# The last group's weighted sum on TensorE, and one late projection fewer

**Trace summary.** The page is one execution under the profiler, slowest core; times in us unless marked ns, Lnnn a source line. Parts: engine busy times, 40 slices in busy tenths (PEclk is TensorE's granted clock), DMA queues, the critical chain, the costliest instruction groups (busy, mean ns, idle before and its releaser), DMA issues.

```text
span 305.3 us, 5275 instructions
## 1 busy us (share of the span) xinstructions
PE 282.8 (93%) x1737; PEld 234.4 (77%) x1737; DVE 227.6 (75%) x527; ACT 143.6 (47%) x221; POOL 157.8 (52%) x168
## 2 busy tenths in 40 slices
PE   4699989999997999999999999999999999999940
PEld 4343434447997998888888999999999999999830
DVE  3897999785668997748869695997977779303695
ACT  1894769335735281652463827328322343322331
POOL 4504778887778784778753352342342342333400
PEclk9999999999999999999999999999999999999995
DMA  7999736474598543865432325886229996156392
GB/s 214 424 402 409 283 115 221 176 232 143 165 257 316 198 164 128 264 205 196 145 123 85 109 88 174 292 268 193 75 66 375 396 398 193 37 157 226 109 302 78
DMA packets 39700, 64.13 MB, mean 210 GB/s; under 512 B 4976, under 2 KB 32112, under 8 KB 39536
## 3 DMA queue, kind: packets, MB, share of 16 engines
q1 hardware_dynamic: 29600, 36.15, 36.4%
q0 software_dynamic: 6528, 18.36, 16.2%
q10 hardware_dynamic: 3536, 9.20, 8.6%
HBM read 40.46 MB, written 23.23 MB: 209 GB/s over the span
## 4 chain that ended last, share of the span: by engine, by line
PE 57%; POOL 18%; issue 9%; DVE 7%; DMA 6%; ACT 2%; ACTq 0%; POOLq 0%; DVEq 0%
PE ps L767 52%; POOL x_rows L517 17%; DMA x_rows<-wgu,place 5%; PE ps L861 4%; DMA wgu<-x_in 1%; DVE late L1311 1%; DVE late L1363 1%; DVE late L1301 1%; POOL wgu L506 1%; DVE wgu L1005 1%; ACT wgu L595 1%; PE ps L777 1%; DVE arena L1052 0%; ACT arena L601 0%; DVE late L1313 0%
## 5 line engine op out<-in xcount | busy, mean ns | idle before, releaser
L767 PE MATMUL ps<-arena,wgu 128*128 128x128 f32 (+1 forms) x1024 | 133.6, 288 | 0.0
L767 PEld LDWEIGHTS ps<-arena,wgu 128*128 128x128 f32 x1024 | 126.0, 192 | 3.1
L528 POOL DMA_INDIRECT y_tok<-arena x56 | 59.2, 1057 | 76.2 <-ACT arena L663 56.4
L517 POOL DMA_INDIRECT x_rows<-wgu,place x64 | 73.4, 1148 | 30.3 <-issue 17.1
L767 PE MATMUL ps<-wdn,arena 128*128 128x256 f32 (+1 forms) x288 | 68.1, 380 | 2.2 <-DVE arena L1213 1.7
L1213 DVE TENSOR_TENSOR arena<-arena,ps 128x512 f32<-128x512 f32 x36 | 24.7, 687 | 48.0 <-ACT arena L656 22.9
L767 PEld LDWEIGHTS ps<-wdn,arena 128*128 128x128 f32 x288 | 52.6, 190 | 8.7 <-DVE arena L1213 1.9
L767 PE MATMUL ps<-arena 128*128 128x512 f32 x96 | 43.3, 600 | 1.6 <-DVE arena L1052 1.6
L663 ACT COPY arena<-ps 128x512 f32<-128x512 f32 x26 | 15.2, 585 | 62.3 <-PE ps L767 55.8
L656 ACT ACTIVATE arena<-ps 128x512 f32<-128x512 f32 x36 | 21.6, 599 | 28.3 <-PE ps L767 28.2
L767 PEld LDWEIGHTS ps<-arena 128*128 128x128 f32 x96 | 17.6, 190 | 21.7 <-issue 18.9
(11 more groups left out here) (146 smaller groups left out, 280.7 us busy)
## 6 DMA issues: line engine op xcount, KB each, us to landing
arena<-x_rows SPq DMA_DIRECT2D x72, 136.0 KB, 3.6
wgu<-wgu_in ACTq DMA_DIRECT2D x16, 512.0 KB, 5.7
kv<-y_tok SPq DMA_DIRECT2D x16, 512.0 KB, 5.7
wdn<-wd_in SPq DMA_DIRECT2D x1, 4096.0 KB, 19.4
wgu<-wgu_in SPq DMA_DIRECT2D x2, 2048.0 KB, 26.6
x_rows<-zeros SPq DMA_DIRECT2D x16, 136.0 KB, 1.8
wgu<-x_in SPq DMA_DIRECT2D x4, 512.0 KB, 6.3
arena<-x_in SPq DMA_DIRECT2D x8, 256.0 KB, 4.8
```

The lines of the kernel that those rows point to most:

```text
L517: pool.indirect_dma_start(out=x_rows, in_=x_row[:, t, :], in_offset=None, out_offset=bass.IndirectOffsetOnAxis(ap=place[:, t, s:s + 1], ax ...
L528: pool.indirect_dma_start(out=y_tok, in_=y_at[slot_of(i)][:, j, :], in_offset=None, out_offset=bass.IndirectOffsetOnAxis(ap=send_at[:, i, ...
L767: ins = nc.tensor.matmul(dst, lhsT(c), rhs(c), start=(c == 0), stop=(c == C - 1))
```

**Starting point.**

- median of 3 runs: 308.45 us (306.85 to 308.85)
- the profiled execution: its own time, and its span: 307.08 us, 305.3 us
- busy: PE, DVE, ACT, POOL: 282.8, 227.6, 143.6, 157.8 us
- 284 to 290 us: PE busy, DVE busy, PE clock, DMA share: 6.00, 3.27, 1.00, 0.37
- 290 to 294 us: the same: 4.00, 3.86, 1.00, 0.94
- 294 to 298 us: the same: 0.00, 3.86, 0.93, 1.02
- 298 to 303 us: the same: 0.00, 3.88, 0.50, 0.21
- last instruction of VectorE ends: 302.57 us
- POOL, an affine select on 128x128 f32: 0.284 us

**Reference program.**

```python
xn = layernorm(x)                               # x: (4, 512, 256) f32, 2048 tokens
# s: time-mixed k, v, r; wkv scan over the sequence; projection with Wo
s = einsum('bsd,hd->bsh', sigmoid(r) * wkv_scan(decay, first, k, v), Wo)
# f: mixture of 16 experts, the best 4 of each token
probs = softmax(xn @ w_router.T); top_w, top_e = top_k(probs, 4)
top_w = top_w / sum(abs(top_w))
for e in range(16):
    coeff = sum(where(top_e == e, top_w, 0.0), -1)
    f += coeff[:, None] * ((silu(xn @ w_gate[e]) * (xn @ w_up[e])) @ w_down[e])
out = x + s * silu(f)
```

**Patch.** Projection and gate of group 2 move into the units (`LATE_S` 2 to 3, so five projections are late), with store 2 and load of `x` for group 6 ahead of the `y` loads of groups 5 and 6. The last group's load is issued before store 3 and the load of its `x`. For the last group GpSimd makes eight 128x128 diagonal matrices of the weights (after unit 28's send), TensorE multiplies them with the loaded rows into two PSUM banks, and ScalarE takes the silu from there. `summed(6)` stands in front of all late gates. `DIAG_AT` is 28. Each f32 product on TensorE appears in the trace as two passes.

```diff
+        diag = wgu[:, E // 2].rearrange("p c n -> p (c n)").rearrange("p (j s n) -> p j s n", j=2, s=TOPK)
-        LATE_S = 2
-        LATE_S_BANK = [B_R, B_G + 1, B_G + 2, B_G + 3, B_R, B_G + 1]
+        LATE_S = 3
+        SUM_BANK = [B_XT, B_HT]
+        DIAG_AT = NEED - E // 4
+        LATE_S_BANK = [B_R, B_G + 1, B_G + 2, B_G + 3, B_R]
@@ sync
-            store(1)
-            load_x(1 + RINGS)
+            for m in range(1, 3):
+                store(m)
+                load_x(m + RINGS)
             rows_ready(NEED)
             load_y(5)
             load_y(6)
-            for m in range(2, 4):
-                store(m)
-                load_x(m + RINGS)
...
             for j in range(2):
                 sp.dma_start(y_ring(q)[:, j], y_groups[:, 2 * last + j]).then_inc(y_last_in[j], 16)
+            store(3)
+            load_x(last)
@@ gpsimd
+            def last_coefs():
+                pool.wait_ge(up_psum, DIAG_AT + 1)
+                pool.wait_ge(weights_ready, 1)
+                for j in range(2):
+                    for k in range(TOPK):
+                        ins = pool.tensor_scalar(diag[:, j, k], ident[:, :], coef4[:, T - 2 + j, k:k + 1], None, ALU.mult)
+                ins.then_inc(diag_ready, 1)
             for i in range(FIRST - 2):
                 send(i)
+                if i == DIAG_AT:
+                    last_coefs()
@@ scalar
                 evac_s(n, LATE_S_BANK[n - LATE_S])
-                if n == LATE_S + 3:
+                if n == 4:
                     silu_acc(5)
-                if n == GROUPS - 1:
+                if n == 6:
                     silu_acc(6)
...
+            q = (GROUPS - 1) % RINGS
+            act.wait_ge(out_stored[q], 16 * ring_uses(GROUPS - 1 - RINGS))
             for j in range(2):
-                act.wait_ge(acc_ready, GROUPS + j)
-                a = acc[:, (GROUPS - 1) % RINGS, j * D:(j + 1) * D]
-                nc.scalar.activation(a, a, ACT.Silu).then_inc(silu_ready, 1)
+                act.wait_ge(sum_psum, j + 1)
+                nc.scalar.activation(acc[:, q, j * D:(j + 1) * D], ps[:, SUM_BANK[j], 0:D], ACT.Silu).then_inc(silu_ready, 1)
@@ tensor
+            def sum_last():
+                pe.wait_ge(diag_ready, 1)
+                pe.wait_ge(last_y_ready, 4)
+                q = (GROUPS - 1) % RINGS
+                for j in range(2):
+                    pe.wait_ge(y_last_in[j], 16)
+                    for k in range(TOPK):
+                        ins = nc.tensor.matmul(ps[:, SUM_BANK[j], 0:D], diag[:, j, k], y4[:, k, (2 * q + j) * D:(2 * q + j + 1) * D],
+                                               start=(k == 0), stop=(k == TOPK - 1))
+                    ins.then_inc(sum_psum, 1)
...
                 for n in range(LATE_S, GROUPS):
                     project_out(n, LATE_S_BANK[n - LATE_S])
+                sum_last()
@@ vector
             summed(5)
-            for m in range(LATE_S, 5):
+            summed(6)
+            for m in range(LATE_S, GROUPS - 1):
                 gated(m)
-            summed(6)
-            gated(5)
-            gated(6)
-            dve.wait_ge(out_stored[q], 16 * ring_uses(last - RINGS))
-            def last_tile(j, slots=range(TOPK)):
-                ...
-            last_tile(0)
-            last_tile(1, range(2))
             last_gated(0)
-            last_tile(1, range(2, TOPK))
             last_gated(1)
```

More of the change, by code:

```diff
@@ L221, in rwkv_times_moe @@
         xg_in = [sem(f"xg_in{i}") for i in range(XG)]
+        diag_ready, sum_psum = sem("diag_ready"), sem("sum_psum")
         send_known, pick_step = sem("send_known"), sem("pick_step")
@@ L1375, in last_gated @@
                 V.tensor_tensor(a, a, xre[:, q, j * D:(j + 1) * D], ALU.add).then_inc(res_ready, 1)
-            last_tile(0)
-            last_tile(1, range(2))
             last_gated(0)
-            last_tile(1, range(2, TOPK))
             last_gated(1)
             with dve.If(once_more > 0):
+                dve.sem_inc(acc_ready, 2)
                 for m in AGAIN:
```

**Forecast.** The last group's load was taken to bound the end: landings at 294.7 and 296.2 us, sums to 298.2, activation 0.42, gate 0.87, so 299.6 against 302.57 us. The 3.0 us gain gave 305.6 us, range 302.8 to 308.6.

**After the run.** Change in run time: -0.96%.

| | before | after |
|---|---|---|
| median time | 308.69 us (306.85 to 309.35, 10 runs) | 305.70 us (304.42 to 306.44, 10 runs) |
| the profiled execution: its time, its span | 307.08, 305.3 us | 304.60, 302.8 us |
| last hidden product on VectorE starts | 280.12 us | 281.69 us |
| last vector instruction ends | 302.57 us | 300.16 us |
| from the one to the other | 22.45 us | 18.47 us |

The ratio is 0.9904, with an interval of 0.9883 to 0.9924: about 1% faster. Some executions of either kernel take about 1.3 us longer than the others at a lower granted clock (after: 0.992 to 0.994 against 0.998 to 1.00), and by their times one of the ten before and four of the ten after are of the shorter kind. The shortest times (306.85 and 304.42 us) are 2.43 us apart and the two profiled spans 2.5 us, against 2.99 us between the medians.

A forecast was written before the change was run, and what follows sets the result against it.

The forecast's parts named there:

- The sum's own terms: End of the tail: second sum done at 298.2 us, activation 0.42, gate 0.87, given as 299.6 us against 302.57.
- VectorE no longer sets the end, the gates are done by 294.5 us: VectorE's tail: 1.75 us later, sums 5 and 6 (6.7 us) and gates 3 to 6 (5.3 us) finish by about 294.5 us.
- The load of the last group sets the end: Tail: the last group's rows are sent last, landing near 290.3 us with the shift; their load then bounds the end.
- It lands at 294.7 and 296.2 us: Last group's load: its two parts, 5.6 and 6.6 us before, land at 294.7 and 296.2 us with other traffic moved.
- The load is issued near 290.8 us, as before: Sync queue: last send lands about 290.3 us with the shift, and the last group's load is issued near 290.8 us.
- The projection costs 1.75 us in the units and gives the same back in the tail: TensorE: group 2's projection, moved forward, costs 10.52 / 6 = 1.75 us; the five late ones still end near 293.7 us.
- The eight products with the diagonal on GpSimd: GpSimd in the units: estimated 2.4 us from 0.28 us per 128x128 instruction, fitting its idle 3.49 us per unit.
- The feared fall of TensorE's clock: Wait for the load: if the clock halves and the load takes 5.6 us, sums end at 303.4 us, kernel 310.6 us.

**Why the prediction was right.**

The main cause of the outcome: the last group's sum left VectorE's queue and its load moved ahead of other traffic on the sync queue, both at once; together they cut the time from the last hidden product to the last vector instruction from 22.45 to 18.47 us. Each alone is worth nothing. With the sum on TensorE in the old order of loads the kernel took 308.16 us (ratio 1.0004); with the new order and the sum on VectorE, 308.58 us (1.0033); with both, and the projections as before, 303.97 us (0.9879). In the kernel before, two things were late together: VectorE's queue (its gates lasted until 296.7 us) and the load (landing about 296.1 and 297.6 us). The sum on TensorE does away with the first, the order with the second. A third lies behind them: in the new order the store of the buffer that VectorE's sum overwrites lands only at about 298 us. With the full change but the sum back on VectorE, whose gates are then done at 294.2 us, VectorE stood 4.65 us for this store and the kernel took 309.79 us. TensorE's sum goes to PSUM and need not wait for it; only the first activation still did, off the chain that ended last.

Point by point:

- The forecast was 305.6 us and the measured time 305.70. The forecast end of the last vector instruction was 299.6 us, measured 300.16. So close an agreement of the times is in part luck: in the profiled executions the last vector instruction ended 2.4 us earlier, not 3.0, against 2.99 us between the medians. The sum's own terms give 299.5 us and, from 308.45 us, 305.4. The ratio, 0.9904, lies just inside "within 1%", which had a chance of 0.51; its interval reaches over 1% faster, which had 0.40.
- "VectorE no longer sets the end, the gates are done by 294.5 us": right. The last gate ended at 294.45 us.
- "The load of the last group sets the end": right. With only a quarter of its bytes the tail shrank by 1.78 us and TensorE ran without a gap.
- "It lands at 294.7 and 296.2 us": the sums started at 294.73 and 296.84. The first was right. The second part landed 0.6 us late, 6.0 us after its issue. As the first sum would have kept TensorE until 296.5 us in any case, that costs about 0.35 us; the second sum took 2.01 us instead of 1.76. These two make the 0.6 us between the forecast end and the measured one. The DMA engines were 0.96 busy from 294 to 298 us, with stores behind the load; that they held its second part up is likely and was not tried.
- "The load is issued near 290.8 us, as before": measured 290.42. But the reason that it is no earlier was not weighed. Before, the last send had landed by about 288.5 us and the load waited two more microseconds in the sync queue behind stores and loads that themselves waited for gates. The new order frees these 2 us (the load is issued 0.1 us after the landing), and the third projection in the units, which delays every send, spends 1.8 of them: the last send started at 287.89 us instead of 286.12.
- "The projection costs 1.75 us in the units and gives the same back in the tail": for TensorE this held (1.57 us before the last hidden product, and the projections end at 293.59 us against 293.74), but for the kernel it is a loss, because the end hangs on the load, which is later with the sends, and TensorE had time to spare while the last rows were sent and loaded. With six late projections again and the load still early, the tail was the same (18.59 and 18.47 us), everything before it 1.77 us earlier, and the kernel took 303.97 us. The forecast time held because it had the load shifted by these 1.75 us; that this part of the change is better left out it did not see. With the quarter load, where TensorE sets the end, the tail is 1.90 us shorter with five late projections (16.69 us) than it is with six and the whole load (18.59 us, also with no wait on TensorE): only there is the time given back.
- The eight products with the diagonal on GpSimd were forecast at 2.4 us in all and took 5.2 us (662 ns each), mis-sized by twice. They delayed the next send, which began at 258.81 us with no wait for its rows. TensorE's beat of 5.74 us per unit did not change, so it cost nothing.
- The feared fall of TensorE's clock did not come. The pause was 1.15 us and the granted clock stayed at 1.00. With the sum on TensorE and the load behind other traffic the pauses were 2.92 us (old order, six late projections) and 2.84 us (full change but the load back behind the store), and it stayed there too.

The place in the queue acts in two ways. The sync engine issues in order: with the sum on TensorE and six late projections the load was issued at 288.51 us ahead of two loads of `x` and a store, and at 290.70 us behind them. And the load then lands sooner after its issue: the same bytes took 4.8 and 5.8 us ahead of them, and 5.9 and 6.8 us behind them. The Trainium skill, page "DMA: Bandwidth & Descriptors", section "Queues, rings and completion order", says that each DMA engine takes descriptors in the order of the ring. By that rule a load that the end waits for lands sooner the less is issued ahead of it, and these two runs agree.

**What to carry to other kernels.**

When two or three chains end within a microsecond or two of each other, cutting one may show nothing (here 1.0004 and 1.0033, against 0.9879 for both), and a test of one part alone would have condemned a good part; test the parts in a square: neither, each alone, both. Work moved from the last stage onto the loop of the engine that paces it was paid in full there (1.57 to 1.77 us for one projection): first ask whether the tail has idle time of that engine while a send and a load are under way, for then it belongs in the tail. A load that the end waits for goes first in its queue, but then look at which buffers the stores behind it hold: here a sum in PSUM was what made the late store harmless. And when the chain of waits names a releaser, see when the engine itself came free: a wait that ends at the same moment as the queue costs nothing.

**What was not expected of the hardware.**

- A GpSimd product of 128x128 f32 with a scalar per partition took 662 ns, where an affine select of the same shape took 284 ns in the kernel before: here one instruction's time on GpSimd was no measure for another's. The group of the eight products in the changed kernel (count, then busy us and mean ns):

```profile
L575 POOL TENSOR_SCALAR wgu<-ident,coef 128x128 f32<-128x128 f32 x8 | 5.2, 662 | 0.0
```

- TensorE's granted clock stayed at the upper level (2.4 GHz) through pauses of 1.15, 2.84 and 2.92 us in the tail. In the kernel before, where TensorE had nothing more to do after 294 us, it was at 1.00 until then, 0.93 over 294 to 298 us and 0.50 (1.2 GHz) after 298 us. The window that holds most of the pause of 2.84 us, and the next (PE busy first, granted clock third from the end):

```profile
294.00:298.00 4.00, 1.16 (x6) 0.73 (x5) 1.71 (x3) 0.97 (x2) 0.00 (x0) 1.00 0.89 246
298.00:303.00 5.00, 3.54 (x16) 2.65 (x15) 1.70 (x4) 0.77 (x2) 0.00 (x0) 1.00 0.66 230
```

- The load's 512 KB parts took 2.1 and 2.2 us to land when cut to 128 KB each, against 4.2 and 6.0 us whole: about 4 us of the second part's landing hang on bytes, its own and those of the part ahead and of the stores beside it.
- With only the last 128 KB store left, the span went on for 4.2 us after the last vector instruction when the load stood behind store 3, and for 2.6 us with the full change; it was seen and not explained.
